# A graph layer with attention in split fp32: the last key tile's three passes packed into two, splits moved off GpSimd, and the last product by halves

## The chip, the core and the metric

The kernel runs on one core of a Trainium2 chip. Five engines work side by side, each through a queue of its own: TensorE (PE; its weight loads are PEld), VectorE (DVE), ScalarE (ACT), GpSimd (POOL) and SyncE (SP), which issues DMA transfers. They wait for one another by semaphores. The metric is the time of one execution on the device in microseconds (us).

## The reference

x has 1354 rows of 256, there are 8 heads, and the same matrix adj is given as both encodings:

```python
q = (x @ Wq).reshape(h, n, d)      # n = 1354, d = 256, h = 8; k and v alike
a = jnp.einsum('hnd,hmd->hnm', q, k) * scale + adj + adj
a = jnp.where(adj == 0.0, -1000000.0, a)
a = jnp.where(adj == 0.0, 0.0, jax.nn.softmax(a, axis=-1))
out = jnp.einsum('hnm,hmd->hnd', a, v)
out = out.transpose(1, 0, 2).reshape(n, h * d) @ Wout
return layernorm(x + out)
```

## The kernel before

**Split products.** Every matrix product is made of fp32r operands in two parts, a high part (the rounded value) and a low part (the rest), in three passes: high by high, high by low, low by high. A high part is made by a copy (mostly on ScalarE), a low part by a subtraction (mostly on VectorE), so that each operand costs two steps ahead of its product.

**Stages.** First q, k and v of all heads are made and spilled to HBM (to about 145 us; the values' last pieces until 214 us, between the first tiles of scores). Then come 8 heads of 11 tiles of 128 queries, 88 steps `i`; `h` is the head and `t` the tile in it. In a step TensorE makes the scores of tile i (18 passes) and then a piece of an earlier group's attention. VectorE adds the bias and finds the row maximum (`bias`), ScalarE takes the exponential (`exp`), VectorE the denominator (`denominator`: `den`, `rden`), ScalarE normalises (`normalise`), and VectorE transposes the probabilities in blocks of 32 (`turn_blocks`) one step later.

**Groups.** Attention is made by groups of two tiles (the last of a head has three): 5 groups a head, `g = 5h + j`, of 256 columns (the last 330). When a group's last tile is turned, 8 DMAs on SyncE's queue (`shuffle`, L401) and 8 on GpSimd's (`shuffle_last`, L540) put the 32-blocks in place as `pt_lo`, with keys on the partitions: 11 key tiles of 128 keys, the last with 74. Then ScalarE rounds it to `pt_hi` (`high`, L639), VectorE leaves the rest in `pt_lo` (`low`, L799), in two halves (key tiles 0 to 4, 5 to 10), and TensorE multiplies with the values (`attend`, L1027): three passes for each key tile and each of two halves `d` of the 256 value columns. ScalarE and VectorE split the product (`product_high`, L647, `product_low`, L812: `o_hi`, `o_lo`), TensorE multiplies with the head's rows of Wout (`project`, L1040) and VectorE adds that up (`add`).

**What sets the order.** All queues are written out by hand, one function call after another in a loop over i; each engine takes its own in that order and stops where it must wait. Which piece of attention stands in step i, `attended(i)` says: at t = 0, 1, 2 the pieces of group 5h-2 (key tiles 0 to 3, 4 to 7, 8 to 10), at t = 3, 4 the halves of 5h-1, at t = 5, 6 those of 5h, and so on. `project(g-1)` stands ahead of a group's first piece. On ScalarE the calls of a step read, cut to what matters:

```python
exp(i)
if t in (2, TILES - 1) and begun(i) >= 0:
    product_high(begun(i))
if t % 2 == 0 and t >= 2 and i not in (V_SOON, END) and begun(i + 1) >= 0:
    high(begun(i + 1), 0)
normalise(i)
```

The values of a head are read back (`vraw`) and split: the high part on ScalarE (`values_high`, at t = 4 and 5), the low part on GpSimd (`split_v`, L503), which also splits Wout's rows (`split_wo`, L511, L514) and the queries of each tile (`split_q`, L495, L498, twice 0.74 us a tile); head 0's low values are made on VectorE (`values_low`).

**The end.** The last tile of the last head is transposed on TensorE, the last group is projected by rows (`project_rows`, L1089), and VectorE adds the residual and makes the layer norm's statistics and result (`residual`, `statistics`, `finish`).

## Time and profile before

| | |
|---|---|
| median of 3 runs | 945.32 us (945.24 to 945.35) |
| the profiled execution | 946.91 us, of which the span from first to last instruction is 945.1 |
| TensorE busy, weight loads | 918.7 us (97%), 842.0 us (89%) |
| VectorE, ScalarE, GpSimd busy | 629.7 us (67%), 518.3 us (55%), 417.8 us (44%) |
| a tile's bias, transpose (VectorE) | 1.63, 1.61 us |
| a tile's exponential, normalisation (ScalarE) | 1.43, 1.43 us |
| attention (L1027) on the chain that ended last | 30% of it; scores (L1004) 28% |

The chain that ended last is followed back from the last instruction: at each step to what released it, or to the instruction before it on its engine. TensorE's busy time is modelled, so what a pass costs is read from how many start in a stretch without a gap. A head lasts about 90.9 us (scores of its first tile at 270.04, 361.2, 452.09 us and so on for heads 1, 2, 3).

### The profile page before, as it was taken

The numbers are of one execution on the slowest core, as the hardware profiler recorded it, in microseconds if no ns is written. First come the engines' busy times: TensorE is split into PE (matmuls) and PEld (weight loads), VectorE is DVE, ScalarE is ACT, GpSimd is POOL, SyncE is SP. The second block draws the span as 40 slices with busy tenths as digits, with TensorE's granted clock in tenths as the row PEclk, the third lists the DMA queues.
The fourth block names the chain that finished last, engine by engine and source line by source line (L and its number), as shares of the span: only waits on it lengthen the run. The fifth ranks groups of instructions, "written<-read, shape, count | busy, mean of one in ns | idle before, by whom it ended". The sixth has DMA issues, their size and how long they took to land.

```text
span 945.1 us, 14703 instructions
## 1 busy us (share of the span) xinstructions
PE 918.7 (97%) x5605; PEld 842.0 (89%) x5605; DVE 629.7 (67%) x832; ACT 518.3 (55%) x595; POOL 417.8 (44%) x553
## 2 busy tenths in 40 slices
PE   6999999998999999999999999999999999999996
PEld 6999988877989999999999999999999999999986
DVE  5634241128677877786778677777778776868767
ACT  4333354447556656655675566466556646656551
POOL 0001011036444844594467356636654675448520
PEclk9999999999999999999999999999999999999998
DMA  8699997775989697979777978798878978895951
GB/s 299 240 376 364 352 363 255 255 211 143 285 209 254 149 264 186 250 158 261 201 229 166 273 201 219 192 274 175 229 208 220 200 232 233 187 228 123 224 92 59
DMA packets 176701, 213.59 MB, mean 226 GB/s; under 512 B 124248, under 2 KB 145286, under 8 KB 174584
## 3 DMA queue, kind: packets, MB, share of 16 engines
q1 hardware_dynamic: 161784, 184.02, 66.4%
q0 software_dynamic: 14848, 28.64, 16.2%
q8 instruction: 44, 0.72, 0.3%
q14 instruction: 25, 0.20, 0.1%
HBM read 110.70 MB, written 42.29 MB: 162 GB/s over the span
## 4 chain that ended last, share of the span: by engine, by line
PE 81%; DVE 8%; ACT 4%; issue 3%; DMA 3%; POOL 0%; SPq 0%; DVEq 0%; ACTq 0%
PE ps L1027 30%; PE ps L1004 28%; PE ps L970 13%; PE ps L984 6%; PE ps L1040 4%; DVE pt_lo L799 4%; DVE den L777 2%; DMA qraw<-q_spill 2%; ACT pt_hi L639 1%; ACT prob L621 1%; DMA land<-in_wk 1%; ACT o_hi L647 0%; PE ps L1089 0%; DVE z L911 0%; ACT eabs L623 0%
## 5 line engine op out<-in xcount | busy, mean ns | idle before, releaser
L1027 PE MATMUL ps<-pt_hi,v_hi 128*128 128x256 f32 (+3 forms) x880 | 255.4, 290 | 6.6 <-DVE pt_lo L799 6.6
L1027 PE MATMUL ps<-pt_hi,v_lo 128*128 128x256 f32 (+3 forms) x880 | 254.0, 289 | 0.0
L1027 PE MATMUL ps<-pt_lo,v_hi 128*128 128x256 f32 (+3 forms) x880 | 253.8, 288 | 0.0
L540 POOL DMA_DIRECT2D pt_lo<-turned x320 | 197.8, 626 | 85.5 <-PE ps L1027 54.8
L621 ACT ACTIVATE prob<-prob,nmin 128x1354 f32<-128x1354 f32 x88 | 125.8, 1429 | 189.2 <-DVE nmin L769 188.4
L1004 PE MATMUL ps<-k_hi,q_hi 128*128 128x512 f32 x528 | 195.0, 369 | 2.0 <-POOL q_lo L498 2.0
L1004 PE MATMUL ps<-k_lo,q_hi 128*128 128x512 f32 x528 | 195.0, 369 | 0.0
L1004 PE MATMUL ps<-k_hi,q_lo 128*128 128x512 f32 x528 | 193.9, 367 | 0.0
L495 POOL TENSOR_TENSOR q_hi<-qraw,zeros 128x256 fp32r<-128x256 f32 x88 | 71.2, 809 | 251.4 <-PE ps L1004 212.5
L1027 PEld LDWEIGHTS ps<-pt_hi,v_hi 128*128 128x128 f32 (+1 forms) x880 | 166.8, 190 | 10.0 <-issue 10.0
L1027 PEld LDWEIGHTS ps<-pt_lo,v_hi 128*128 128x128 f32 (+1 forms) x880 | 166.8, 190 | 0.0
L1027 PEld LDWEIGHTS ps<-pt_hi,v_lo 128*128 128x128 f32 (+1 forms) x880 | 166.6, 189 | 0.0
L629 ACT ACTIVATE prob<-prob,rden 128x1354 f32<-128x1354 f32 x88 | 125.5, 1426 | 55.3 <-DVE rden L780 54.5
L799 DVE TENSOR_TENSOR pt_lo<-pt_lo,pt_hi 128x1280 fp32r<-128x1280 f32 (+1 forms) x80 | 140.2, 1752 | 21.7 <-ACT pt_hi L639 21.7
L791 DVE STREAM_TRANSPOSE turned<-prob 128x1376 f32<-128x1376 f32 x87 | 139.7, 1606 | 6.5 <-ACT prob L629 6.5
L769 DVE CUSTOM_DVE_ANT_0 prob<-ps,edge,floor 128x1354 f32<-128x1354 f32 x88 | 143.2, 1627 | 0.1
L639 ACT ACTIVATE pt_hi<-pt_lo 128x1280 fp32r<-128x1280 f32 (+1 forms) x80 | 115.1, 1438 | 8.9 <-DMA pt_lo<-turned 8.9
L1004 PEld LDWEIGHTS ps<-k_hi,q_hi 128*128 128x128 f32 x528 | 99.5, 189 | 18.8 <-POOL q_lo L498 2.2
L1004 PEld LDWEIGHTS ps<-k_lo,q_hi 128*128 128x128 f32 x528 | 99.4, 188 | 15.9
L1004 PEld LDWEIGHTS ps<-k_hi,q_lo 128*128 128x128 f32 x528 | 99.3, 188 | 15.7
L765 DVE MEMSET gate<- 128x1 f32 x88 | 5.2, 59 | 154.7 <-PE ps L1004 154.7
L587 ACT ACTIVATE out_buf<-ps 128x1808 f32<-128x1808 f32 x24 | 40.4, 1685 | 79.6 <-PE ps L970 79.6
(96 smaller groups left out, 1259.0 us busy)
## 6 DMA issues: line engine op xcount, KB each, us to landing
edge<-e_spill SPq DMA_DIRECT2D x85, 677.0 KB, 6.2
pt_lo<-turned SPq DMA_DIRECT2D x192, 88.0 KB, 4.9
pt_lo<-turned POOLq DMA_DIRECT2D x192, 88.0 KB, 4.4
kraw<-k_spill SPq DMA_DIRECT2D x8, 1354.0 KB, 8.2
qraw<-q_spill SPq DMA_DIRECT2D x8, 1354.0 KB, 12.1
v_spill<-v_out SPq DMA_DIRECT2D x40, 256.0 KB, 3.6
vraw<-v_spill SPq DMA_DIRECT2D x8, 1280.0 KB
e_spill<-edge SPq DMA_DIRECT2D x11, 677.0 KB, 9.3
```

The lines of the kernel that those rows point to most:

```text
L495: nc.gpsimd.tensor_tensor(hi, src, zeros[:, :, :].rearrange("p c (a w) -> p c a w", a=4), ALU.add).then_inc(q_hi, 1)
L540: pool.dma_start(dst[SQ * q:SQ * q + SQ, 0:nb, a * WIDE[j]:a * WIDE[j] + w], src[SQ * a:SQ * a + SQ, q:BLOCKS:4, 0:w]).then_inc(moved_last ...
L621: nc.scalar.activation(prob[b][:, 0:N], prob[b][:, 0:N], ACT.Exp, bias=nmin[:, b:b + 1], scale=-1.0, accum_out=dsum[:, b:b + 1]).then_inc( ...
L629: nc.scalar.activation(prob[b][:, 0:N], prob[b][:, 0:N], ACT.Copy, scale=rden[:, b:b + 1]).then_inc(normed, 1)
L639: nc.scalar.activation(pt_hi_t[:, k0:k1, 0:c], pt_lo_of(g)[:, k0:k1, 0:c].bitcast(FP32), ACT.Copy).then_inc(pt_hi, 1)
L769: nc.vector.tensor_tensor_reduce(out=prob[b][:, 0:N], in0=score, in1=edge[e][:, :], scale=2.0, scalar=floor[:, t:t + 1], op0=ALU.add, op1= ...
L791: nc.vector.transpose(dst[:, :, SQ * s:SQ * s + SQ], prob[i % 2][:, :].rearrange("p (b w) -> p b w", w=SQ)).then_inc(blocked, 1)
L799: nc.vector.tensor_tensor(p, p.bitcast(FP32), pt_hi_t[:, k0:k1, 0:c].bitcast(FP32), ALU.subtract).then_inc(pt_lo, 1)
L970: last = nc.tensor.matmul(sets[s][:, c, 0:WIN], w2[m][a][:, k, col:col + P], xt2[b][:, k, part * STEP:part * STEP + WIN], start=k == 0 and ...
L984: last = nc.tensor.matmul(ps[0:rows, bank * BANK:(bank + 1) * BANK], xt2[a][:, k, t * P:t * P + rows], wv2[b][:, k, c * BANK:(c + 1) * BAN ...
L1004: last = nc.tensor.matmul(score[:, n0:n1], q2[i % 2][a][:, dc, :], k2[b][:, dc, n0:n1], start=n == 0, stop=n == 5)
L1027: last = nc.tensor.matmul(o_ps[:, d, 0:c], v2[a][0:rows, k, d * P:(d + 1) * P], p, start=k == 0 and n == 0, stop=k == TILES - 1 and n == 2)
```

## The change

1. *Two passes for the last key tile.* It has 74 keys, 64 + 10 (`REST`). Its third pass (low values by high probabilities) is put into free partitions of the other two. VectorE copies the 10 last probability columns of each tile behind its end ahead of the transpose (`double`), copies 32 rows of `pt_hi` into partitions 96 to 127 of `pt_hi` and the next 32 into those of `pt_lo` (`pack`, once a group), and lays out the values to match, in the last tile of the high values and a new tile `v_second` (`values_pack`, three copies a head, and one small DMA on GpSimd's queue).
2. *Splits.* GpSimd no longer splits values and Wout. VectorE makes the low values (`values_low`, at t = 3 and 4) and Wout's low part (`wout_low`), ScalarE Wout's high part (`wout_high`), at t = 5 (in head 0 at t = 2).
3. *Order.* In heads 1 to 7 ScalarE's `high` of t = 2 stands ahead of `exp`. In head 0 VectorE makes `low(0, 1)` right behind the values' second half, ahead of the transpose and the denominator.
4. *The end.* The last group's second half of attention runs `d` by `d` (`attend_last`), each half is split and projected by itself, and the normalisation of the first tiles is cut in two.

```diff
+REST = LAST - 2 * SQ
...
-            def split_v(h, half):
-                k0, k1 = HALVES[half]
-                pool.wait_ge(v_hi, 2 * h + half + 1)
-                nc.gpsimd.tensor_tensor(v2[1][:, k0:k1, :], vraw[:, k0:k1, :], v2[0][:, k0:k1, :].bitcast(FP32),
-                                        ALU.subtract).then_inc(v_lo, 1)
-            def split_wo(h):
-                pool.wait_ge(wo_loaded, 16 * (h + 1))
-                if h > 0:
-                    pool.wait_ge(y_done, GROUPS * h)
-                for c in range(DC):
-                    nc.gpsimd.tensor_tensor(wo2[0][:, c, :], wo_raw[:, c, :],
-                                            zeros[:, :, :].rearrange("p c n -> p (c n)"), ALU.add).then_inc(wo_hi, 1)
-                pool.wait_ge(wo_hi, DC * (h + 1))
-                nc.gpsimd.tensor_tensor(wo2[1][:, :, :], wo_raw[:, :, :], wo2[0][:, :, :].bitcast(FP32),
-                                        ALU.subtract).then_inc(wo_ready, 1)
...
-                if t in (4, 5) and h > 0:
-                    split_v(h, t - 4)
                 if t == 5:
-                    split_wo(h)
+                    pool.wait_ge(v_copied, 3 * (h + 1))
+                    pool.dma_start(v2[0][LAST:LAST + REST, TILES - 1, :], v2[1][2 * SQ:LAST, TILES - 1, :]
+                                   ).then_inc(v_moved, 16)
...
+            def wout_high(h):
+                act.wait_ge(wo_loaded, 16 * (h + 1))
+                if h == 0:
+                    spilled_all(act)
+                else:
+                    act.wait_ge(y_done, GROUPS * h)
+                nc.scalar.activation(wo2[0][:, :, :], wo_raw[:, :, :], ACT.Copy).then_inc(wo_hi, 1)
...
+                    values_high(0, 0)
                     for n in behind[1:]:
                         evacuate(n)
                     behind = ()
-                    values_high(0, 0)
                     high(0, 0)
+                if t == 2 and h > 0:
+                    high(begun(i + 1), 0)
                 exp(i)
+                if t == (2 if h == 0 else 5):
+                    wout_high(h)
...
-                if t % 2 == 0 and t >= 2 and i not in (V_SOON, END) and begun(i + 1) >= 0:
+                if t % 2 == 0 and t >= 4 and i not in (V_SOON, END) and begun(i + 1) >= 0:
...
+            def last_high(d):
+                act.wait_ge(half_done, d + 1)
+                act.wait_ge(y_done, g)
+                nc.scalar.activation(o2[0][:, d, 0:COLS[-1]], o_ps[:, d, 0:COLS[-1]], ACT.Copy).then_inc(o_hi, 1)
+            last_high(0)
+            last_high(1)
+            deviation(6, LAST_TILES[0])
...
+            def double(i):
+                dve.wait_ge(normed, i + 1)
+                nc.vector.tensor_copy(prob[i % 2][:, N:N + REST], prob[i % 2][:, N - REST:N]).then_inc(doubled, 1)
             def turn_blocks(i):
                 h, t = i // TILES, i % TILES
                 j, s = place(t)
                 g = GROUPS * h + j
                 dst = turned[g % 2][:, 0:BLOCKS * WIDE[j]].rearrange("p (b w) -> p b w", w=WIDE[j])
-                dve.wait_ge(normed, i + 1)
+                double(i)
+                dve.wait_ge(doubled, i + 1)
...
+            def pack(g):
+                c = COLS[g % GROUPS]
+                dve.wait_ge(pt_lo, 2 * g + 2)
+                for n, p in enumerate((pt_hi_t, pt_lo_of(g))):
+                    nc.vector.tensor_copy(p[3 * SQ:P, TILES - 1, 0:c], pt_hi_t[SQ * n:SQ * n + SQ, TILES - 1, 0:c]
+                                          ).then_inc(packed, 1)
+            def values_pack(h):
+                dve.wait_ge(v_lo, 2 * h + 2)
+                last_hi, last_lo = (v[:, TILES - 1, :] for v in v2)
+                nc.vector.tensor_copy(v_second[0:3 * SQ, :], last_hi[0:3 * SQ, :]).then_inc(v_copied, 1)
+                nc.vector.tensor_copy(v_second[3 * SQ:P, :], last_lo[SQ:2 * SQ, :]).then_inc(v_copied, 1)
+                nc.vector.tensor_copy(last_hi[3 * SQ:P, :], last_lo[0:SQ, :]).then_inc(v_copied, 1)
+            def values_low(h, half):
                 k0, k1 = HALVES[half]
-                dve.wait_ge(v_hi, half + 1)
+                dve.wait_ge(v_hi, 2 * h + half + 1)
...
+            def wout_low(h):
+                dve.wait_ge(wo_hi, h + 1)
+                nc.vector.tensor_tensor(wo2[1][:, :, :], wo_raw[:, :, :], wo2[0][:, :, :].bitcast(FP32), ALU.subtract
+                                        ).then_inc(wo_ready, 1)
...
+                if V_SOON <= i < END and i != V_SOON + 1:
                     turn_blocks(i - 1)
                 if i == V_SOON:
-                    values_low(0)
+                    values_low(0, 0)
                     low(0, 0)
                 if i == V_SOON + 1:
-                    values_low(1)
+                    values_low(0, 1)
+                    low(0, 1)
+                    values_pack(0)
+                    pack(0)
+                    turn_blocks(i - 1)
...
+                if t in (3, 4) and h > 0:
+                    values_low(h, t - 3)
+                if t == 4 and h > 0:
+                    values_pack(h)
+                if t == 5 and h > 0:
+                    wout_low(h)
...
+            finish(0, 0, 6)
+            residual(5)
+            last_low(0, 0, COLS[-1])
+            statistics(LOTS[5], 6)
+            last_low(1, 0, P)
+            last_low(1, P, COLS[-1])
+            finish(1, 6, LAST_TILES[0])
...
+            def passes(g, k):
+                (v_h, v_l), high, low = (v[:, k, :] for v in v2), pt_hi_t[:, k, :], pt_lo_of(g)[:, k, :]
+                if k == TILES - 1:
+                    return (v_h, high), (v_second, low)
+                return (v_h, high), (v_h, low), (v_l, high)
...
+                    if k == TILES - 1:
+                        pe.wait_ge(packed, 2 * g + 2)
+                        pe.wait_ge(v_copied, 3 * h + 3)
+                        pe.wait_ge(v_moved, 16 * h + 16)
                     for d in range(DC):
-                        for n, (a, p) in enumerate(((0, high), (0, low), (1, high))):
-                            last = nc.tensor.matmul(o_ps[:, d, 0:c], v2[a][0:rows, k, d * P:(d + 1) * P], p,
-                                                    start=k == 0 and n == 0, stop=k == TILES - 1 and n == 2)
+                        for n, (v, p) in enumerate(passes(g, k)):
+                            last = nc.tensor.matmul(o_ps[:, d, 0:c], v[:, d * P:(d + 1) * P], p[:, 0:c],
+                                                    start=k == 0 and n == 0, stop=k == TILES - 1 and n == 1)
...
+            def attend_last(g):
+                c, (k0, k1) = COLS[-1], HALVES[1]
+                pe.wait_ge(pt_lo, 2 * g + 2)
+                pe.wait_ge(end_lo, 3)
+                pe.wait_ge(packed, 2 * g + 2)
+                for d in range(DC):
+                    for k in range(k0, k1):
+                        for n, (v, p) in enumerate(passes(g, k)):
+                            last = nc.tensor.matmul(o_ps[:, d, 0:c], v[:, d * P:(d + 1) * P], p[:, 0:c],
+                                                    start=False, stop=k == k1 - 1 and n == 1)
+                    last.then_inc(half_done, 1)
...
-            attend(g, HALVES[1][0], TILES)
-            for b in range(3):
-                project_rows(b)
+            attend_last(g)
+            for d in range(DC):
+                for b in range(3):
+                    project_rows(b, d)
```

The order on ScalarE at t = 2 of head 2, before (`pt_hi` is written by `high`, `o_hi` by `product_high`; the first row is the normalisation of t = 1):

```order
L629 ACTIVATE prob_93<-prob_93,rden 128x1354
L621 ACTIVATE prob_92,dsum<-prob_92,nmin 128x1354
L623 ACTIVATE eabs<-nmin,minus_floor 128x1
L647 ACTIVATE o_hi<-ps 128x2x256
L639 ACTIVATE pt_hi<-pt_lo_99 128x1650
L629 ACTIVATE prob_92<-prob_92,rden 128x1354
L639 ACTIVATE pt_hi<-pt_lo_99 128x1980
```

and now:

```order
L618 ACTIVATE prob_94<-prob_94,rden 128x1354
L628 ACTIVATE pt_hi<-pt_lo_100 128x1650
L610 ACTIVATE prob_93,dsum<-prob_93,nmin 128x1354
L612 ACTIVATE eabs<-nmin,minus_floor 128x1
L636 ACTIVATE o_hi<-ps 128x2x256
L618 ACTIVATE prob_93<-prob_93,rden 128x1354
L628 ACTIVATE pt_hi<-pt_lo_100 128x1980
```

`high` of 1650 columns has moved from behind `product_high` to the head of the step, ahead of exp; nothing else in the step moves.

The order on VectorE from `low` at t = 4 to the addition at t = 5 in head 2, before (`den`, `rden`: denominator; `ISA`: bias; L799 `low`, L812 `product_low`):

```order
L799 TENSOR_TENSOR pt_lo_99<-pt_lo_99,pt_hi 128x5x256
L812 TENSOR_TENSOR o_lo<-ps,o_hi 128x660
...
L769 ISA prob_92,nmin<-ps,edge_75,floor 128x1354
...
L791 STREAM_TRANSPOSE turned_91<-prob_93 128x43x32
L777 SCALAR_TENSOR_TENSOR den<-eabs,nabs,dsum 128x1
L780 RECIPROCAL rden<-den 128x1
L799 TENSOR_TENSOR pt_lo_99<-pt_lo_99,pt_hi 128x6x256
L823 COPY acct<-ps 128x2x330
```

and now:

```order
L813 TENSOR_TENSOR pt_lo_100<-pt_lo_100,pt_hi 128x5x256
L846 TENSOR_TENSOR o_lo<-ps,o_hi 128x660
L835 TENSOR_TENSOR v_lo<-vraw,v_hi 128x1536
L828 COPY v_second<-v_hi 96x256
L829 COPY v_second<-v_lo 32x256
L830 COPY v_hi<-v_lo 32x256
...
L778 ISA prob_93,nmin<-ps,edge_75,floor 128x1354
...
L793 COPY prob_94<-prob_94 128x10
L805 STREAM_TRANSPOSE turned_92<-prob_94 128x43x32
...
L813 TENSOR_TENSOR pt_lo_100<-pt_lo_100,pt_hi 128x6x256
L821 COPY pt_hi<-pt_hi 32x256
L821 COPY pt_lo_100<-pt_hi 32x256
L857 COPY acct<-ps 128x2x330
L840 TENSOR_TENSOR wo_lo<-wo_raw,wo_hi 128x512
```

Between `product_low` and the bias stand the second half of the values and three copies; the 10-column copy stands ahead of the transpose, two copies behind `low`, and Wout's low part behind the addition.

The order on VectorE at t = 5 of head 0, behind the bias, before:

```order
L791 STREAM_TRANSPOSE turned_90<-prob_92 128x43x32
L806 TENSOR_TENSOR v_lo<-vraw,v_hi 128x1536
L777 SCALAR_TENSOR_TENSOR den<-eabs,nabs,dsum 128x1
L780 RECIPROCAL rden<-den 128x1
L799 TENSOR_TENSOR pt_lo_110<-pt_lo_110,pt_hi 128x6x256
```

and now:

```order
L835 TENSOR_TENSOR v_lo<-vraw,v_hi 128x1536
L813 TENSOR_TENSOR pt_lo_111<-pt_lo_111,pt_hi 128x6x256
L828 COPY v_second<-v_hi 96x256
L829 COPY v_second<-v_lo 32x256
L830 COPY v_hi<-v_lo 32x256
L821 COPY pt_hi<-pt_hi 32x256
L821 COPY pt_lo_111<-pt_hi 32x256
L793 COPY prob_93<-prob_93 128x10
L805 STREAM_TRANSPOSE turned_91<-prob_93 128x43x32
L786 SCALAR_TENSOR_TENSOR den<-eabs,nabs,dsum 128x1
```

`low` of 6 x 256 columns has moved from behind the denominator to right behind the values' split; the transpose and the denominator now stand behind it and five copies.

## Rows read from the trace of the kernel before

**Rows 1.** Who waited for whom: total us, times, longest us.
```profile
PE ps L1027 <- DVE pt_lo L799: 6.6, 16, 2.1
```

**Rows 2.** The chain that ended last, in order: start us, us, what.
```profile
228.59 5.97 PE ps L1027 x36
...
249.43 18.43 DMA qraw<-q_spill
...
486.43 5.45 PE ps L1027 x36
...
521.93 4.27 PE ps L1027 x36
```

**Rows 3.** Timeline, t = 2 of head 3, and a head's last shuffles: start us, us.
```profile
459.58 8.60 SPq L401 DMA_DIRECT2D pt_lo<-turned  x8
...
472.24 1.43 ACT L621 ACTIVATE prob<-prob,nmin 128x1354 f32<-128x1354 f32 x1 [2.86 <-DVE nmin L769]
474.32 1.57 ACT L639 ACTIVATE pt_hi<-pt_lo 128x1650 fp32r<-128x1650 f32 x1
474.46 0.69 DVE L812 TENSOR_TENSOR o_lo<-ps,o_hi 128x512 fp32r<-128x512 f32 x1
475.92 1.88 DVE L799 TENSOR_TENSOR pt_lo<-pt_lo,pt_hi 128x1650 fp32r<-128x1650 f32 x1 [0.78 <-ACT pt_hi L639]
477.95 0.39 PE L1027 MATMUL ps<-pt_hi,v_hi 128*128 128x330 f32 x1 [0.21 <-DVE pt_lo L799]
...
823.12 8.52 SPq L401 DMA_DIRECT2D pt_lo<-turned  x8
```

**Rows 4.** The last transfer of those two shuffles (source L401).
```profile
L401 SPq DMA_DIRECT2D pt_lo<-turned x1: 1449/1449/1449, 466.7 to 466.7; - x1
DMA to landing us min/median/max: 5.7/5.7/5.7
...
L401 SPq DMA_DIRECT2D pt_lo<-turned x1: 878/878/878, 830.8 to 830.8; - x1
DMA to landing us min/median/max: 4.3/4.3/4.3
```

**Rows 5.** Timeline, t = 5 to 7 of head 3.
```profile
499.01 3.50 POOL L503 TENSOR_TENSOR v_lo<-vraw,v_hi 128x1536 fp32r<-128x1536 f32 x1
499.25 3.27 DVE L777 SCALAR_TENSOR_TENSOR den<-eabs,nabs,dsum 128x1 f32<-128x1 f32 x1 [0.32 <-ACT eabs L623]
...
505.50 1.62 DVE L769 CUSTOM_DVE_ANT_0 prob<-ps,edge,floor 128x1354 f32<-128x1354 f32 x1
...
511.86 0.69 DVE L812 TENSOR_TENSOR o_lo<-ps,o_hi 128x512 fp32r<-128x512 f32 x1 [0.31 <-ACT o_hi L647]
...
513.07 0.28 PE L1040 MATMUL ps<-o_hi,wo_hi 128*128 128x256 f32 x1
```

**Rows 6.** Groups of instructions by form: count, busy us, mean ns, idle before.
```profile
L799 DVE TENSOR_TENSOR pt_lo<-pt_lo,pt_hi 128x1536 fp32r<-128x1536 f32 x32 | 59.9, 1871 | 1.4 <-ACT pt_hi L639 1.4
...
L780 DVE RECIPROCAL rden<-den 128x1 f32<-128x1 f32 x88 | 14.4, 164 | 3.0
...
L731 DVE CAST wq_hi<-land 128x2048 fp32r<-128x2048 f32 x2 | 2.4, 1220 | 0.0
```

**Rows 7.** Timeline, t = 5 to 7 of head 0.
```profile
225.60 2.85 DVE L799 TENSOR_TENSOR pt_lo<-pt_lo,pt_hi 128x1536 fp32r<-128x1536 f32 x1
...
228.38 1.62 DVE L769 CUSTOM_DVE_ANT_0 prob<-ps,edge,floor 128x1354 f32<-128x1354 f32 x1
...
235.23 0.69 DVE L812 TENSOR_TENSOR o_lo<-ps,o_hi 128x512 fp32r<-128x512 f32 x1 [0.79 <-ACT o_hi L647]
...
238.13 0.28 PE L1040 MATMUL ps<-o_hi,wo_hi 128*128 128x256 f32 x1
```

**Rows 8.** Two stretches: busy us (count) of each engine, TensorE's clock, DMA share, GB/s.
```profile
228.50:232.00 3.50, 3.41 (x16) 3.44 (x17) 3.18 (x4) 1.96 (x4) 1.27 (x2) 0.52 0.15 58
936.00:938.80 2.80, 2.80 (x15) 2.61 (x14) 1.92 (x6) 0.29 (x1) 0.00 (x0) 0.56 0.30 99
```

More of the change, by code:

```diff
@@ L236, in program @@
         moved_last = [sem(f"moved_last{b}") for b in range(2)]
-        pt_hi, pt_lo, av_done = sem("pt_hi"), sem("pt_lo"), sem("av_done")
+        pt_hi, pt_lo, av_done, half_done = sem("pt_hi"), sem("pt_lo"), sem("av_done"), sem("half_done")
         o_hi, o_lo, y_done, y_added = sem("o_hi"), sem("o_lo"), sem("y_done"), sem("y_added")
@@ L299, in end_piece @@
             k0, k1, bank = ENDS[n]
-            rows = min(P, N - k0 * P)
+            rows = min(P, N + REST - k0 * P)
             got = ps[0:rows, bank * BANK:bank * BANK + (k1 - k0) * END_ROWS].rearrange("p (k a i) -> p k a i", a=3, i=SQ)
@@ L710, in _ @@
             end_high(2)
-            deviation(0, LAST_TILES[0])
-            product_high(g)
+            deviation(0, 6)
+            def last_high(d):
[5 more added lines that the diff above has]
+            deviation(6, LAST_TILES[0])
             for t in LAST_TILES:
@@ L851, in _ @@
                     turn_blocks(i)
+                if i == 2:
+                    wout_low(0)
                 if (t == 0 or t % 2 == 1 and t >= 3) and begun(i) >= 0:
-                    low(begun(i), 1)
+                    if i != V_SOON + 1:
+                        low(begun(i), 1)
+                        pack(begun(i))
                     if begun(i) > 0:
@@ L914, in _ @@
             g = GROUPS * H - 1
+            double(END)
             residual(0)
             low(g - 1, 1)
+            pack(g - 1)
             add(g - 2)
@@ L925, in _ @@
             end_low(2)
+            dve.wait_ge(end_lo, 3)
+            pack(g)
             residual(2)
             add(g - 1)
-            for n in (3, 4, 5):
+            for n in (3, 4):
                 residual(n)
                 statistics(LOTS[n], n + 1)
-            finish(0, 0, LAST_TILES[0])
-            for b in range(3):
-                last_low(b)
+            finish(0, 0, 6)
[5 more added lines that the diff above has]
+            finish(1, 6, LAST_TILES[0])
             for b in range(3):
@@ L1012, in attend @@
                     if g == 0:
[L1013 removed]
+                        pe.wait_ge(v_free, V_PIECES - 2)
                     else:
@@ L1037, in project @@
                     pe.wait_ge(y_added, g)
+                else:
+                    pe.wait_ge(v_free, V_PIECES)
                 for e in range(DC):
@@ L1085, in project_rows @@
                 bank = LAST_BANK[b] * BANK
-                pe.wait_ge(o_lo, GROUPS * H + b)
+                pe.wait_ge(o_lo, GROUPS * H + (d if b == 0 else 2 * d))
                 pe.wait_ge(y_added, GROUPS * H - 1)
-                for n, (d, (a, p)) in enumerate((d, ab) for d in range(DC) for ab in TERMS):
+                for n, (a, p) in enumerate(TERMS):
                     last = nc.tensor.matmul(ps[0:n1 - n0, bank:bank + D], o2[a][:, d, n0:n1], wo2[p][:, d, :],
-                                            start=n == 0, stop=n == 5)
-                last.then_inc(y_done, 1)
+                                            start=d == 0 and n == 0, stop=d == 1 and n == 2)
+                if d == 1:
+                    last.then_inc(y_done, 1)
             g = GROUPS * H - 1
@@ L1105, in _ @@
             rows_back(5)
-            attend(g, HALVES[1][0], TILES)
-            for b in range(3):
-                project_rows(b)
+            attend_last(g)
+            for d in range(DC):
+                for b in range(3):
+                    project_rows(b, d)
 def kernel(x, adj, L0_gnn_Wq, L0_gnn_Wk, L0_gnn_Wv, L0_gnn_Wout):
```

25 lines of the change are left out of this document (10 added, 15 removed).

## The prediction, made before the changed kernel had run

> **What bounds the kernel now.** I read the page first: TensorE is busy for 918.7 of 945.1 us, no other engine for more than 67%. Then who waited for whom: TensorE waits for a `pt_lo` tile 16 times, 6.6 us in all [rows 1]; two of these waits are in head 0 (1.27 and 2.11 us), the other fourteen are two in each of heads 1 to 7, at about 0.23 us. The chain of waits in order of time [rows 2] then gives the price of a pass, since TensorE streams without a gap: 36 passes of 256 columns in 4.27 us, 0.119 each, and 36 of 330 columns in 5.45 us, 0.151 each. Six of each 36 are of the last key tile, with 74 rows, and leave no mark in these sums: a pass costs by its columns. So the kernel is bound by TensorE, but within 0.2 us of its suppliers twice a head, and what a faster TensorE then meets must be read stage by stage. I write t for a tile's place in its head (0 to 10) and take head 3, which begins at 452 us.
>
> **The passes taken away.** Each group loses two passes (one for each `d`), 80 in all: 64 of 256 and 16 of 330 columns, 64 x 0.119 + 16 x 0.151 = 10.0 us. That is the most the packing can give. In a head they lie at t = 2 (0.24), t = 4 (0.30) and t = 6, 8, 10 (0.24 each).
>
> **The order on ScalarE at t = 2.** In heads 1 to 7 `high(5h-1, 0)` now stands ahead of `exp(i)`. It waits for the shuffle of the last group of the head before. That shuffle is issued on SyncE's queue at 459.58 [rows 3], and its last transfer is issued at 466.7 and lands 5.7 later, at 472.4 [rows 4]. In the kernel before, ScalarE starts the exponential of t = 2 at 472.24 and comes to `high` at 474.32, when the data is there. Now it must stop until 472.4 and do 1.57 us of `high` first. Behind it on ScalarE stand exp, `product_high` and the normalisation; for them wait VectorE's `den`, `product_low` and then `low(5h-1, 0)`, the very tile for which TensorE waits. From the start of exp to the end of `product_low` the rows show 475.15 - 472.24 = 2.91; `low` takes 1.88, and TensorE starts 0.15 later. With D the time from the shuffle's first issue to its landing, TensorE starts the tile at D + 0.3 + 1.57 + 2.91 + 1.88 + 0.15 = D + 6.8 after that first issue (0.3: two of the new 10-column copies lie ahead of the issue, at 0.06 to 0.17 each, see below). Before it was 477.95 - 459.58 = 18.4 in this head, 18.4 to 18.8 in all seven. D is 12.8 here, 12.0 in the last head [rows 3, 4], 13.9 at the most (head 2) and 12.9 in the mean of seven. So TensorE starts 12.9 + 6.8 - 18.4 = 1.3 us later in the mean (0.4 to 2.2), 9.0 us over seven heads. The passes saved at t = 2, and those saved at t = 10 of the head before (the shuffle hangs on VectorE's queue from t = 10 on, not on TensorE), only make this wait longer; they give nothing.
>
> **VectorE's queue from t = 3 to t = 7.** VectorE gets `values_low`, `values_pack`, `wout_low`, two pack copies a group and a 10-column copy a tile. Prices: the splits by the same shape of `low`, 1.75 us for 128x1536 [rows 6] and 1.5 for 128x1280; a copy of 32 x 256 lies between a pure column share of the 128x2048 cast (1220 ns: 0.15) and that plus a fixed part as long as a reciprocal of one column (164 ns: 0.31), I take 0.22; the 10-column copy by the reciprocal, 0.17 at most. Per head some 8 us, but 3.5 us of stalls go: while GpSimd splits the values (499.01, 3.50 us) the one-column `den` takes 3.27 us instead of 0.22 and ends with it [rows 5]. This ends the second wait of each head (t = 6), 7 x 0.25 = 1.8 us. Followed from `low` at t = 2 with the durations of the table: `low` ends at 479.1; bias to 480.6; exp and `den` 1.8, `low(5h-1, 1)` 2.2 (its row beside 1980 columns: 485.2), pack 0.6, `add` 0.7; values 1.5: 488.0; bias to 489.6. On ScalarE exp and sum 1.7, `high` 1.27, normalise 1.43, `product_high` 0.7, values 1.48 (to 495.9); on VectorE values 1.75 and three copies 0.7: 498.3, the bias of t = 5, 2 us after its scores, to 499.9; copy and transpose 1.8, `den` 0.4, `low(5h, 1)` 1.75 to 503.9, where TensorE asks at 505.4; pack 0.5, `add` 0.8, `wout_low` 0.7: 505.9, the bias of t = 6, 0.4 later than before (505.50). The next thing late is `product_low(5h)`: it ended at 512.55, TensorE's projection started at 513.07 [rows 5]. Now the one is 0.4 later, and TensorE too (1.2 from t = 3, less 0.30, 0.24 and the wait of 0.26): about 0.5 us of slack as before, no cost in the sum, 0 to 1 us a head as its bounds. Of the passes behind t = 3, those of t = 4, 6 and 8 count: 7 x 0.78 = 5.5 us.
>
> **Head 0.** There `low(0, 1)` stood behind the transpose, the values' split and `den`, started at 225.60, took 2.85 beside GpSimd's weight split, and TensorE waited 2.11 us and then ran 36 passes in 5.97 us [rows 2, 7], because its clock was granted at about half (0.52 of 2.4 GHz, so 1.2) from 228.5 to 232 [rows 8]. Now `low` comes right behind the values' split, at about 222.5, and ends at 224.3, before the scores do (225.8): the 36 passes (34 now) end 4.5 us earlier. Behind them stand five copies (1.2), the 10-column copy and the transpose (1.8) and `den` (0.4), so that the bias of t = 6 starts at 227.8 instead of 228.38; bias 1.6, and on ScalarE exp and sum 1.7, `high` 1.27, normalise 1.43, `product_high` 0.6, then `product_low` 0.69 follow, and `product_low(0)`, which ended at 235.92, ends at 235.1: TensorE must wait for that, and its projection moves from 238.13 to 235.2, by 2.9. With one pair of passes more the head gives 3.0 us; the transfer of the next head's queries, 18.43 us, which ends the head with a wait of 2 us, is issued behind GpSimd's split for t = 10 and moves with it.
>
> **The end.** The last group hangs on its shuffle (the chain from t = 8 on: two shuffles one behind the other), so that the passes of the last two groups give nothing. `pack(g)` puts 0.6 us on VectorE, `last_low` by halves takes away TensorE's wait of 1.8 us and, as the clock need not fall, its half-rate stretch (0.56 from 936 to 938.8) [rows 8]; but VectorE's own chain of residuals, statistics and normalisations stays, and loses its 1.1 us of idle time against 0.8 us of new work: 0.3 us.
>
> **Sum.** Head 0 -3.0; passes -5.5; waits at t = 6 -1.8; the later start at t = 3 +9.0; clock +1.0; end -0.3: -0.6 us. The clock term: waits of 2.11 and 1.8 us were followed by the low clock, one of 1.27 was not; in two heads of seven (D over 13.8) the new wait is near 2.4 us. One fall cost 5.97 - 4.27 = 1.7 us; I take 1.0 between 0 and 3.4. The profiled execution took 946.91 us (span 945.1 and 1.8 around it), 1.6 above the median of the runs; on the median 945.32 the sum gives 944.7.
>
> **Rivals.** (1) *The shuffle is there in time.* If it lands when ScalarE comes (about 470.6 in this head, D near 11), `high` costs nothing, and all passes count: -3.0 - 7 x (1.25 + 0.25) - 0.3 = -13.8, 931.5 us. Against it: all seven D are 12.0 or more, and no step of the shuffle is changed. A D shorter by 0.6 us gives 940.5. (2) *VectorE is late at t = 7* (slower). The splits and copies that moved there meet GpSimd's query splits, which still run twice a tile. For a meeting the rows speak with `den`: it waited until GpSimd's instruction was done. If it costs more than the 0.5 us that are left behind `product_low(5h)`, TensorE waits for the rest in each head: two meetings with a query split of 0.74 us, 1.5 - 0.5 = 1.0 us a head, +7 us, 951.7. Against it: by the rows GpSimd issues shuffles until about 498 at t = 4 and 5, and so comes to its split when the value copies are nearly done. (3) *The passes are not on the path at all*: 945.3. Against it: TensorE streams.
> The Trainium skill speaks for rival 2 (SBUF — State Buffer, "SBUF: two separate sides"): VectorE and GpSimd share one pair of ports under an exclusive lock held for the whole instruction, and a copy of fp32 within SBUF takes it too. The wait of 3.27 us agrees with that; whether the new copies take the lock no row here shows. By the lock at every meeting the time would be the 951.7 of rival 2, by the order of GpSimd's work in the rows 944.7.
>
> **Chances and range.** Forecast as summed 0.52, its own range 942 to 948 (the bounds of copies, clock and D): 0.14 of it faster, 0.28 the same, 0.10 slower. Rival 1, whole or in part (931 to 942), 0.22. Rival 2, 948 to 953, 0.22. Rival 3 0.04. A measurement here can tell 0.2%, 1.9 us. Faster 0.36, same 0.32, slower 0.32. The range reaches into both rivals, 937 to 951, and leaves out 0.1 at either end.
>
> **What the profile after would show.** 80 passes less on TensorE's attention line. At t = 2 of heads 1 to 7 ScalarE idle until the shuffle lands, `high` ahead of exp, and TensorE waiting there for `o_lo` and then `pt_lo`, 0.6 to 2.4 us a head: if these waits are 0.3 us, the step fails and the time is near 932. `den` at 0.22 us throughout. No wait at t = 6; one for `o_lo` at t = 7 would be rival 2. In head 0 a wait of about 1.5 us at the first projection in place of 2.1 at the attention. The last projection without the low clock. The number fails most easily in D.

## The result, and the profile after

The changed kernel took 957.37 us in the median of 6 runs (953.15 to 958.83), the kernel before 945.51 on the same chip (945.24 to 949.56): a ratio of 1.010, 95% interval 1.0075 to 1.0124. It is slower by 1.0%, 12.7 us above the forecast and beyond the top of its range. On a second chip the ratio was 1.011 (1.0094 to 1.0125). The profiled execution has a span of 956.9 us against 945.1, 11.8 us more.

First the waits of TensorE again, as in [rows 1] (total us, times, longest us):

```profile
PE ps L1118 <- DVE o_lo L846: 19.5, 16, 2.9
...
PE ps L1090 <- DVE pt_lo L813: 2.2, 6, 1.3
PE ps L1134 <- DVE z L931: 2.0, 1, 2.0
...
PE ps L1090 <- DMA v_hi<-v_lo: 1.0, 1, 1.0
```

Before, two waits a head were for `pt_lo`. Now TensorE waits for `o_lo`, the low part of the product ahead of the projection, 16 times and 19.5 us: two in each of heads 1 to 7, at t = 3 and at t = 7, one in head 0, and one at the end (0.98 us) that stood before too. Where these cost time shows in the start of the first score pass of each of the 88 steps, after against before. Added up over heads 1 to 7 (t = 10 over six), each line a step's length after less its length before:

```
t = 3   +14.8 us   (0.9 to 4.3 a head)
t = 4    -2.2
t = 6    -4.7
t = 7    +8.1      (0.9 to 1.7 a head)
t = 8    -1.7
t = 10   -1.5
others   +0.2
head 0   -1.8;   ahead of head 0 +0.4;   the last step and the end +0.1
```

**t = 2 and 3** of head 3 (timeline: start us, us, engine, line; in brackets the idle time ahead and what ended it), which answer to [rows 3]:

```profile
462.30 1.26 SPq L407 DMA_DIRECT2D pt_lo<-turned  x2
...
475.18 1.58 ACT L628 ACTIVATE pt_hi<-pt_lo 128x1650 fp32r<-128x1650 f32 x1 [3.47 <-DMA pt_lo<-turned]
...
476.67 1.41 ACT L610 ACTIVATE prob<-prob,nmin 128x1354 f32<-128x1354 f32 x1
...
478.26 0.57 ACT L636 ACTIVATE o_hi<-ps 128x512 fp32r<-128x512 f32 x1
...
478.87 0.69 DVE L846 TENSOR_TENSOR o_lo<-ps,o_hi 128x512 fp32r<-128x512 f32 x1
...
479.48 1.87 DVE L813 TENSOR_TENSOR pt_lo<-pt_lo,pt_hi 128x1650 fp32r<-128x1650 f32 x1
...
479.61 0.39 PE L1118 MATMUL ps<-o_hi,wo_hi 128*128 128x256 f32 x1 [1.21 <-DVE o_lo L846]
...
481.49 0.39 PE L1090 MATMUL ps<-pt_hi,v_hi 128*128 128x330 f32 x1 [0.19 <-DVE pt_lo L813]
```

The last transfer of that shuffle landed 5.8 us after its issue (source L407, one transfer):

```profile
L407 SPq DMA_DIRECT2D pt_lo<-turned x1: 1536/1536/1536, 469.3 to 469.3; - x1
...
DMA to landing us min/median/max: 5.8/5.8/5.8
```

The shuffle is issued at 462.30; its last transfer goes out at 469.3 and lands at 475.16, 12.9 us after the first issue. ScalarE stands idle until 475.18, and exp, `product_high`, `product_low` and `low` follow one behind the other. TensorE begins the projection at 479.61, after a wait of 1.21, and the tile at 481.49, 6.33 us behind the landing.

**t = 5 to 7** of head 3, answering to [rows 5]:

```profile
498.03 1.76 DVE L835 TENSOR_TENSOR v_lo<-vraw,v_hi 128x1536 fp32r<-128x1536 f32 x1 [0.53 <-ACT v_hi L645]
...
499.82 0.71 DVE L828 CAST v_second<-v_hi 96x256 fp32r<-96x256 f32 x1
...
500.56 0.29 DVE L829 CAST v_second<-v_lo 32x256 fp32r<-32x256 f32 x1
...
500.74 0.75 POOL L501 TENSOR_TENSOR q_hi<-qraw,zeros 128x256 fp32r<-128x256 f32 x1
...
500.88 0.77 DVE L830 CAST v_hi<-v_lo 32x256 fp32r<-32x256 f32 x1
...
501.57 0.73 POOL L504 TENSOR_TENSOR q_lo<-qraw,q_hi 128x256 fp32r<-128x256 f32 x1
...
501.69 1.62 DVE L778 CUSTOM_DVE_ANT_0 prob<-ps,edge,floor 128x1354 f32<-128x1354 f32 x1
...
505.16 0.22 DVE L786 SCALAR_TENSOR_TENSOR den<-eabs,nabs,dsum 128x1 f32<-128x1 f32 x1
...
509.28 1.62 DVE L778 CUSTOM_DVE_ANT_0 prob<-ps,edge,floor 128x1354 f32<-128x1354 f32 x1
...
515.64 0.69 DVE L846 TENSOR_TENSOR o_lo<-ps,o_hi 128x512 fp32r<-128x512 f32 x1 [0.30 <-ACT o_hi L636]
...
516.39 0.38 PE L1118 MATMUL ps<-o_hi,wo_hi 128*128 128x256 f32 x1 [0.68 <-DVE o_lo L846]
```

`den` takes 0.22 us now, and the wait at t = 6 is gone. But between the end of the values' split (499.79) and the bias (501.69) the three copies take 1.9 us. The third one takes 0.77 instead of the second one's 0.29: it is issued at 500.88, while GpSimd's `q_hi` runs from 500.74 to 501.49, and ends 0.16 behind it, at 501.65. From there on VectorE is late: the bias of t = 6, `product_low` at 515.64, and TensorE with a wait of 0.68. In heads 2 and 5 that wait is 1.39 and 1.37: there VectorE meets GpSimd's next split as well, at t = 6 (in head 2 Wout's low part takes 1.17 us instead of 0.68, in head 5, where two of the value copies are held up, a pack copy 0.81 instead of 0.29).

**TensorE's clock** behind three of the waits at t = 3 and one at the end (stretch: us, busy us of PE, PEld, DVE, ACT, POOL with counts, TensorE's clock, DMA share, GB/s):

```profile
481.50:485.00 3.50, 3.50 (x23) 3.50 (x24) 3.32 (x6) 2.29 (x4) 1.27 (x2) 1.00 1.15 184
573.10:576.60 3.50, 3.50 (x18) 3.50 (x19) 3.47 (x6) 2.74 (x3) 2.99 (x2) 0.63 1.22 169
850.70:854.20 3.50, 3.50 (x16) 3.50 (x17) 3.47 (x6) 2.65 (x3) 2.99 (x3) 0.54 1.15 177
932.00:936.00 4.00, 3.97 (x21) 4.00 (x22) 2.92 (x3) 1.64 (x4) 0.00 (x0) 0.57 0.00 0
```

The waits of 2.93 us in head 4 and 2.26 in head 7, and one of 2.01 for the residual at the end (1.16 before), were followed by stretches at 0.54 to 0.63 of 2.4 GHz, near the lower level of 1.2; the wait of 1.21 in head 3 was not.

**Head 0**, answering to [rows 7]: TensorE waits 1.02 us for the last value rows and 1.22 for `o_lo`, in place of the 2.11 and the low clock:

```profile
231.47 0.36 PE L1090 MATMUL ps<-pt_hi,v_hi 128*128 128x256 f32 x1 [1.02 <-DMA v_hi<-v_lo]
...
237.12 0.39 PE L1118 MATMUL ps<-o_hi,wo_hi 128*128 128x256 f32 x1 [1.22 <-DVE o_lo L846]
```

### The profile page after: what moved, and what is told of

Same layout as the page of the kernel before. It is cut to its first block, busy times and chain, and to the rows that moved or that the text cites. A ratio compares the mean times of both kernels' runs of the same rounds, so it can differ in the third digit from the quotient of the medians.

```text
span 956.9 us, 14784 instructions
## 1 busy us (share of the span) xinstructions
PE 914.1 (96%) x5525; PEld 833.8 (87%) x5525; DVE 692.5 (72%) x1047; ACT 522.2 (55%) x605; POOL 354.0 (37%) x523
## 4 chain that ended last, share of the span: by engine, by line
PE 46%; DVE 16%; issue 15%; ACT 8%; DMA 7%; SPq 6%; POOL 0%; DVEq 0%; ACTq 0%
PE ps L1024 13%; PE ps L1058 12%; PE ps L1090 11%; PE ps L1038 6%; SPq L407 6%; DMA pt_lo<-turned 5%; DVE pt_lo L813 3%; PE ps L1118 3%; ACT prob L610 2%; DVE k_lo L766 2%; DMA qraw<-q_spill 2%; ACT prob L618 2%; DVE turned L805 2%; DVE v_lo L835 2%; DVE prob L778 1%
## 5 line engine op out<-in xcount | busy, mean ns | idle before, releaser
L1090 PE MATMUL ps<-pt_hi,v_hi 128*128 128x256 f32 (+1 forms) x868 | 249.7, 289 | 3.2 <-DVE pt_lo L813 2.2
L1090 PE MATMUL ps<-pt_lo,v_hi 128*128 128x256 f32 (+1 forms) x790 | 227.8, 288 | 0.0
L1090 PE MATMUL ps<-pt_hi,v_lo 128*128 128x256 f32 (+1 forms) x790 | 227.8, 288 | 0.0
L501 POOL TENSOR_TENSOR q_hi<-qraw,zeros 128x256 fp32r<-128x256 f32 x88 | 77.9, 885 | 297.0 <-PE ps L1058 259.1
L1090 PEld LDWEIGHTS ps<-pt_hi,v_hi 128*128 128x128 f32 x868 | 164.5, 190 | 4.8 <-issue 4.7
L813 DVE TENSOR_TENSOR pt_lo<-pt_lo,pt_hi 128x1280 fp32r<-128x1280 f32 (+1 forms) x80 | 136.1, 1701 | 19.4 <-ACT pt_hi L628 19.4
L1090 PEld LDWEIGHTS ps<-pt_lo,v_hi 128*128 128x128 f32 x790 | 149.8, 190 | 0.0
L1090 PEld LDWEIGHTS ps<-pt_hi,v_lo 128*128 128x128 f32 x790 | 149.7, 189 | 0.0
```

Source lines behind the costliest of these rows:

```text
L501: nc.gpsimd.tensor_tensor(hi, src, zeros[:, :, :].rearrange("p c (a w) -> p c a w", a=4), ALU.add).then_inc(q_hi, 1)
L813: nc.vector.tensor_tensor(p, p.bitcast(FP32), pt_hi_t[:, k0:k1, 0:c].bitcast(FP32), ALU.subtract).then_inc(pt_lo, 1)
L1090: last = nc.tensor.matmul(o_ps[:, d, 0:c], v[:, d * P:(d + 1) * P], p[:, 0:c], start=k == 0 and n == 0, stop=k == TILES - 1 and n == 1)
```

## The experiments

Theory A came from those rows: two separate causes, ScalarE's order at t = 2 and the value copies at t = 5. Each experiment undoes or does one part. The ratios are to the kernel before on the same chip, with 95% intervals.

| kernel | median us | ratio |
|---|---|---|
| order_alone | 953.81 | 1.0063 (1.0042 to 1.0083) |
| copies_scalar | 948.97 | 1.0018 (0.9998 to 1.0037) |
| high_back | 952.25 | 1.0049 (1.0030 to 1.0067) |
| both_mended | 935.95 | 0.9866 (0.9844 to 0.9888) |
| changed_again | 957.70 | 1.0110 (1.0094 to 1.0125) |
| split_behind | 940.40 | 0.9932 (0.9918 to 0.9946) |
| third_pass | 941.32 | 0.9935 (0.9921 to 0.9949) |
| head0_too | 940.81 | 0.9922 (0.9897 to 0.9948) |

The first four ran on one chip (before: 947.33), the last four on another (before: 946.99). The steps' sums, from the profiled runs, worked out as above against the profile of before:

| us | changed | order_alone | copies_scalar | high_back | split_behind | both_mended | third_pass |
|---|---|---|---|---|---|---|---|
| t = 3 | +14.8 | +6.0 | +13.0 | +0.1 | +0.6 | +0.1 | +0.1 |
| t = 4, 8, 10 | -5.3 | 0.0 | -5.3 | -5.3 | -5.3 | -5.3 | -0.1 |
| t = 6 | -4.7 | -0.1 | -5.1 | -1.8 | -5.1 | -5.1 | -3.4 |
| t = 7 | +8.1 | 0.0 | -0.1 | +11.8 | +4.0 | -0.1 | -0.1 |
| head 0 | -1.8 | 0.0 | -1.8 | -1.2 | -1.7 | -1.8 | -1.6 |

Not in the table: t = 0 of head 1 is 1.4 to 1.6 us longer in order_alone, high_back, split_behind, both_mended and third_pass than in the profile of before. There the clock fell to 0.50 behind the wait of 1.8 to 2.6 us for the queries that ends head 0; in the profiles of before, changed and copies_scalar it did not fall behind that wait. The changed kernel shows both, as the profile of changed_again has the fall, so it is no part of the change. The sums of changed_again at t = 3 and t = 7 are +13.5 and +7.4.

### high_back: the order on ScalarE undone in the changed kernel

```diff
-                if t == 2 and h > 0:
-                    high(begun(i + 1), 0)
                 exp(i)
...
-                if t % 2 == 0 and t >= 4 and i not in (V_SOON, END) and begun(i + 1) >= 0:
+                if t % 2 == 0 and t >= 2 and i not in (V_SOON, END) and begun(i + 1) >= 0:
```

> The changed kernel with one thing undone: at t = 2 of heads 1 to 7 ScalarE's rounding of the last group's tile stands again behind the exponential and the high part of the product. Theory A (two separate lateness terms: 14.8 us from ScalarE stopping for the shuffle at t = 2, 7.9 us from the value copies on VectorE at t = 5): the waits of 0.6 to 2.9 us for o_lo at t = 3 go, a wait of about 0.45 us for pt_lo stands there, those of 0.7 to 1.4 us at t = 7 stay; 941 us, 939 to 945. Theory B (the copies ahead of the shuffle make the last group's tile late whatever ScalarE's order): waits of 1 us and more stay at t = 3, 951 us or more.

Here theory A missed by 11 us. The cost at t = 3 did go (+0.1), but the waits at t = 7 did not stay at 0.7 to 1.4 us: they grew to 1.4 in every head, and t = 7 cost 11.8 us instead of 8.1. The timeline of head 3 shows why (the copies, GpSimd's splits among them, and TensorE at t = 7):

```profile
498.89 0.80 DVE L826 CAST v_second<-v_hi 96x256 fp32r<-96x256 f32 x1
...
499.60 0.74 POOL L501 TENSOR_TENSOR q_hi<-qraw,zeros 128x256 fp32r<-128x256 f32 x1
...
499.73 0.77 DVE L827 CAST v_second<-v_lo 32x256 fp32r<-32x256 f32 x1
...
500.41 0.73 POOL L504 TENSOR_TENSOR q_lo<-qraw,q_hi 128x256 fp32r<-128x256 f32 x1
...
500.53 0.77 DVE L828 CAST v_hi<-v_lo 32x256 fp32r<-32x256 f32 x1
...
501.33 1.62 DVE L776 CUSTOM_DVE_ANT_0 prob<-ps,edge,floor 128x1354 f32<-128x1354 f32 x1
...
516.54 0.38 PE L1116 MATMUL ps<-o_hi,wo_hi 128*128 128x256 f32 x1 [1.40 <-DVE o_lo L844]
```

Now two 32-row copies take 0.77, each ending 0.16 us behind the end of one of GpSimd's two splits, and the three take 2.4 us together. In the changed kernel the split began 0.9 us behind the first copy, here 0.7: that lets one copy more meet it. At t = 6 one of the pack copies then meets GpSimd's next split, and takes 0.81 instead of 0.29:

```profile
507.23 0.81 DVE L819 CAST pt_lo<-pt_hi 32x256 fp32r<-32x256 f32 x1
```

In head 3 the copies at t = 5 make VectorE 0.74 us later than in the changed kernel (from the start of the scores of t = 5), this one 0.52 more. The two causes are not independent, then: with the order of the change the two queues meet at another place, and the cost at t = 7 is smaller. That it is TensorE's lateness at t = 3 that shifts the meeting is argued and not shown: in head 5 of the changed kernel, with a wait at t = 3, two copies met as well.

### order_alone: the order on ScalarE put into the kernel before

```diff
+                if t == 2 and h > 0:
+                    high(begun(i + 1), 0)
                 exp(i)
...
-                if t % 2 == 0 and t >= 2 and i not in (V_SOON, END) and begun(i + 1) >= 0:
+                if t % 2 == 0 and t >= 4 and i not in (V_SOON, END) and begun(i + 1) >= 0:
```

> The kernel before with one thing done: at t = 2 of heads 1 to 7 ScalarE's rounding of the last group's tile stands ahead of the exponential. Theory A: TensorE starts that tile 6.3 us behind the landing of the shuffle, instead of 18.5 us behind its first issue; with the 12.0 to 13.9 us that the shuffle takes it waits about 1 us a head longer, and the clock falls in one to three heads: 953 us, 950 to 958. Theory B: no more than 1 us above the kernel before, 945 to 946.5.

It took 0.63% more, 6 us. The kernel before gets slower by this one move, and but for the fall of the clock at the start of head 1 (1.4 us, see above) its profile is longer at t = 3 alone. In all seven heads TensorE starts the tile 6.33 to 6.34 us behind the landing (298.53 behind 292.20 in the first, 849.03 behind 842.69 in the last), where before it started 18.4 to 18.8 us behind the first issue. The shuffles took 12.2 to 14.0 us here, 13.0 in the mean: 13.0 + 6.3 - 18.4 = 0.9 a head, 6 us in all. Theory B is out. No wait at t = 3 passed 1.71 us and the clock did not fall there, where theory A had it fall in one to three heads, so the 6 us at t = 3 are the price of the order without the clock.

### copies_scalar and both_mended: the value copies on ScalarE

```diff
+            def values_pack(h):
+                act.wait_ge(v_lo, 2 * h + 2)
+                last_hi, last_lo = (v[:, TILES - 1, :] for v in v2)
+                nc.scalar.activation(v_second[0:3 * SQ, :], last_hi[0:3 * SQ, :].bitcast(FP32), ACT.Copy
+                                     ).then_inc(v_copied, 1)
...
                     high(begun(i), 1)
+                if t == 5 and h > 0:
+                    values_pack(h)
...
-                if t == 4 and h > 0:
-                    values_pack(h)
```

The function and its call are ScalarE's, the call taken out is VectorE's.

> The changed kernel with the three value copies of heads 1 to 7 on ScalarE, where it idles for 4 us at t = 5, instead of on VectorE; the order at t = 2 as in the change. Theory A: the bias of t = 5 starts 1.9 us earlier, the seven waits for o_lo at t = 7 (0.7 to 1.4 us) go, those at t = 3 stay: 950.5 us, 948 to 953. Theory C (it is the sum of VectorE's new work from t = 3 on, Wout's split and the packing of the probabilities above all, and not the value copies): a wait of 0.5 us or more stays at t = 7, 954 us or more.

> The changed kernel with both: ScalarE's order at t = 2 as before the change, and the three value copies on ScalarE. Theory A: neither the waits at t = 3 (but for 0.45 us) nor those at t = 7 are left; of the saved passes those of t = 4, 6, 8 and 10 count: 935 us, 932 to 938, faster than the kernel before by 1%. Theories B and C: not under 943.

copies_scalar has the order of the change and comes out 0.18% above the kernel before (the interval reaches to no change): the cost at t = 7 is gone (-0.1) and all of the cost at t = 3 is left (+13.0). both_mended has the order undone too, and is 1.34% faster than the kernel before, by the estimate of theory A to within 1 us: both costs are gone at once. Its profile has no wait at t = 7, and the copies take 0.42 us each on ScalarE, in time in which it would idle; one of three is shown, with TensorE's waits of the whole run:

```profile
PE ps L1098 <- DVE pt_lo L823: 2.6, 8, 1.3
PE ps L1126 <- DVE o_lo L856: 2.2, 2, 1.2
```

```profile
493.00 0.42 ACT L650 ACTIVATE v_second<-v_hi 96x256 fp32r<-96x256 f32 x1 [0.45 <-DVE v_lo L845]
```

From both_mended up, the order costs 1.5% (copies_scalar) and the copies 1.9% (high_back); in the changed kernel the two together cost 2.4 to 2.5%, not 3.4%. both_mended beats both kernels.

### split_behind: the copies left on VectorE, GpSimd's split moved behind them

```diff
+                if t == 5:
+                    pool.wait_ge(v_copied, 3 * (h + 1))
+                    pool.dma_start(v2[0][LAST:LAST + REST, TILES - 1, :], v2[1][2 * SQ:LAST, TILES - 1, :]
+                                   ).then_inc(v_moved, 16)
                 if i + 2 < H * TILES:
                     split_q(i + 2)
-                if t == 5:
-                    pool.wait_ge(v_copied, 3 * (h + 1))
...
```

> The changed kernel itself, on the chip of the next three, so that they can be compared with it: 1.0% above the kernel before.

> The kernel of high_back with one thing more: GpSimd's split of the queries at t = 5 stands behind the value copies instead of ahead, so that the two cannot meet; the copies stay on VectorE. Theory D (it is the meeting that costs): the copies take 0.71, 0.29 and 0.29 us instead of 0.80, 0.77 and 0.77, the bias of t = 5 starts 1.05 us earlier, the seven waits for o_lo at t = 7 fall from 1.55 to about 0.5 us: 0.75% below high_back, about 0.25% below the kernel before. Theory E (three more instructions on VectorE ahead of that bias cost it, meeting or not): within 0.2% of high_back.

changed_again gave 1.1%, as on the first chip. split_behind is 1.2% below high_back: more than theory D had, and theory E is out. VectorE does the same work as in high_back, three copies ahead of the bias of t = 5:

```profile
495.35 0.29 DVE L826 CAST v_second<-v_hi 96x256 fp32r<-96x256 f32 x1
...
495.67 0.29 DVE L827 CAST v_second<-v_lo 32x256 fp32r<-32x256 f32 x1
...
495.99 0.29 DVE L828 CAST v_hi<-v_lo 32x256 fp32r<-32x256 f32 x1
...
496.57 0.53 POOL L541 DMA_DIRECT2D v_hi<-v_lo  x1 [0.40 <-DVE v_hi L828]
...
497.11 0.75 POOL L501 TENSOR_TENSOR q_hi<-qraw,zeros 128x256 fp32r<-128x256 f32 x1
```

All three take 0.29 (0.28 to 0.48 over the heads), the first one too, which had taken 0.71 to 0.85 in every head of the other two kernels. So that one had also been held up, though most of its span lies ahead of the split's recorded start. Theory D was too low because it took 0.71 for the copy's own price, and because it left out a second effect: behind a late bias of t = 5 everything on VectorE is late. In high_back the scores of t = 6 wait for that bias, which costs t = 5 0.9 us over the heads, and the attention of t = 6 waits for `low` (in head 3 it starts 3.91 us behind its scores, in split_behind 3.72); t = 6 gains 3.3 us. At t = 7 four heads keep a wait of 0.66 us; there GpSimd's next split, that of t = 6, meets VectorE's split of Wout, which takes 1.06 instead of 0.68 (head 2).

### third_pass: the passes priced by themselves

```diff
                 if k == TILES - 1:
-                    return (v_h, high), (v_second, low)
+                    return (v_h, high), (v_second, low), (v_second, low)
```

> The kernel of both_mended with TensorE's third pass on the last key tile back (it repeats the second one, so that this tile's second product is counted twice); everything else of the change stays. It prices the 80 passes by themselves. By the rows: 10.0 us in all, of which those at t = 4, 6, 8 and 10 are on the path: 7 x 1.03 = 7.2 us, and about 1 us of head 0: 0.85% above both_mended. Rival: the gain over the kernel before comes from GpSimd's splits, and the passes are hidden: within 0.2% of both_mended.

0.7% above both_mended, 6.5 us by the ratios; the passes are on the path. At t = 4, 8 and 10 the gain of 5.3 us goes but for 0.1, at t = 6 1.7 of 5.1. What is left of t = 6 (-3.4) and of head 0 (-1.6) is the rest of the change: the splits taken off GpSimd and, in head 0, the new order on VectorE.

### head0_too: the same for head 0

```diff
+                if i == 5:
+                    pool.wait_ge(v_copied, 3 * (h + 1))
+                    pool.dma_start(v2[0][LAST:LAST + REST, TILES - 1, :], v2[1][2 * SQ:LAST, TILES - 1, :]
+                                   ).then_inc(v_moved, 16)
                 if i + 2 < H * TILES:
                     split_q(i + 2)
...
+                if i == V_SOON + 1:
+                    values_pack(0)
```

The first block is GpSimd's, the second ScalarE's, behind exp of t = 5.

> The kernel of both_mended, with head 0's three value copies on ScalarE as well, and GpSimd's small transfer of the values there ahead of its split of the queries. Head 0's waits are 1.04 us for that transfer and 1.21 us for o_lo. By the trace VectorE comes about 2 us earlier to the bias of t = 6 and GpSimd's split no longer meets a copy: both waits go, 2 us less than both_mended, 1.35 to 1.45% below the kernel before. Rival: the next head's queries, whose transfer of 18 us ends head 0, are issued no earlier; then less than 0.5 us is gained.

The rival held, and more than that: 0.78% below the kernel before, where both_mended had 1.34%. At t = 8 TensorE is 3.5 us ahead of both_mended (1.6 of them stood ahead of head 0 already, where the two kernels do not differ), and then it waits 8.49 us for the next head's queries instead of 2.00:

```profile
241.91 5.12 SPq L384 DMA_DIRECT2D vraw<-v_spill  x1
...
249.32 0.57 SPq L429 DMA_DIRECT2D qraw<-q_spill  x1
...
271.03 0.80 PE L1071 MATMUL ps<-k_hi,q_hi 128*128 128x512 f32 x1 [8.49 <-POOL q_lo L504]
```

The same two issues in both_mended:

```profile
243.16 2.81 SPq L384 DMA_DIRECT2D vraw<-v_spill  x1
...
248.05 0.60 SPq L429 DMA_DIRECT2D qraw<-q_spill  x1
```

In both profiles the queries leave behind the read of the values; that issue holds SyncE's queue for 5.12 us here and for 2.81 in both_mended, and the queries then need 19.8 us to land instead of 17.4. The runs of head0_too spread from 934.62 to 943.04. What sets the end of head 0 is the queue of transfers, and it moved the wrong way; why the values' issue took longer was not tried.

## Why the prediction was wrong

**The step that failed** is VectorE's queue at t = 7: "about 0.5 us of slack as before, no cost in the sum, 0 to 1 us a head as its bounds". The chain up to there came out nearly as written: taken from the start of the head (its first score pass, 453.99 now and 451.93 before), the bias of t = 4 ended at 489.7 (489.6 forecast), the first copy's input was there at 497.7 (497.6 by the terms). Then 0.7 us stood for the three copies and they took 1.9; the bias of t = 6 started 1.3 later than forecast, the slack of 0.5 became a wait of 0.7 and more, and 8.1 us were lost where nothing was in the sum. Of these 1.2 us too much, about 0.3 is the price of the copies (0.29 each and short gaps, 0.96 in all, in split_behind), the rest the meeting. The argument against rival 2, that GpSimd would come to its split "when the value copies are nearly done", held by the recorded starts: the split is recorded from 500.74, and three copies of 0.29 begun at 499.82 would have ended at 500.8. What it lacked is that the first one is held up as well: it took 0.71, and so brought the third into the split; and 0.2 us earlier decide between one 32-row copy held up and two. With the split moved behind them (split_behind) the first copy is not held up; why it is held up ahead of the split's recorded start stays open.

**Rival 2 was the mechanism**, with a chance of 0.22 and 951.7 us. That was the forecast with 7 us on top, 944.7 + 7, and so held the later start at t = 3 too. The measured time is 5.7 us above it: 1.1 of that is t = 7 itself (8.1 us), most of the rest is in the next points. That high_back came out near it, at 952.25, is chance: it has rival 2 without the order on ScalarE.

**The later start at t = 3** was right as a mechanism and too small: +9.0 and +1.0 for the clock, against +14.8, of which 1.7 is the passes saved at t = 10 that come back here, as the text had said they would: 13.1 to compare with 10.0. The formula had TensorE start D + 6.5 us behind the first issue, and 0.3 for a later issue; it started D + 6.33 behind it, in every head where the clock held. But D was 13.3 us in the mean of the seven (12.9 before, 2.8 us over the seven), and in six heads the first issue came 0.7 us later in the head (462.30, 8.31 behind the head's first score pass, against 7.65), not 0.3: 0.4 for the two 10-column copies, 0.24 for the pass saved at t = 10. The clock fell in two heads, as assumed, and cost 2.2 us there and not 1.0 (what t = 3 of heads 4 and 7 has beyond D + 6.33 and the later issue): the slow stretch reached into the projection and beyond it. The term had been read from three waits; the trace of before holds a fourth, 2.02 us ahead of head 1, that no fall followed.

**The passes and the waits at t = 6**: -5.5 and -1.8 forecast; t = 4, 6 and 8 together gave -8.5, of which third_pass puts 5.4 down to the passes. The wait at t = 6 was worth 3.0: from pass to pass TensorE lost 0.39 to 0.44 us there (0.23 to 0.27 of it shown as a wait), and the forecast took 0.25.

**Head 0**: -3.0 forecast, -1.8 measured. `low` did come early, and the clock did not fall. Left out were the transfer of the value rows, which GpSimd issues behind its splits (a wait of 1.02 us), and a 10-column copy that takes 1.07 us because it meets GpSimd's split at 227.28. **The end**: -0.3 forecast, +0.1 measured; the last projection is no longer at the low clock, as forecast, but the wait for the residual, 1.16 us before, is 2.01 now and is followed by one at 932.

**The rule weighed ahead of the result**, the Trainium skill's (SBUF — State Buffer, "SBUF: two separate sides"), was that VectorE and GpSimd hold one pair of ports by turns and for a whole instruction, fp32 copies included. The trace agrees: copies of 0.17 and 0.29 us took 0.57 to 1.07 when they were issued near the start of a split of 0.75, and ended within 0.2 us of its end; with the split behind them (split_behind) the value copies took 0.29 again. Whether two instructions meet had to be read from both queues, and a fifth of a microsecond decided how many did.

## What to carry to other kernels

Work moved onto an engine must be priced together with whatever it can meet there on another engine, meeting by meeting; where the order of two queues is closer than the error of the estimate, take the case in which they meet as the forecast, or move the work to an engine on which the rows show no meeting (on ScalarE the copies took 0.42 us beside GpSimd's split too, in idle time, and turned +1.0% into -1.3%, with the order on ScalarE undone). An instruction moved ahead of others in a queue must be there in time in every pass, not in the mean: behind a late input everything after it in the queue is late too. Two costs of one change may hide one another, so that undoing one alone shows too little, as high_back did.
